# Output projection of a small audio tower: 32-bit operands over 128 and 64 inputs, or 16-bit high and low halves over 96 and 96

### What is the reference?

```
h = tok(x)                                                 # (128, 46, 192): patches times W, plus bias
h = h + attn(layernorm(h))                                 # causal attention within a clip, one head of 192
h = h + ffn(layernorm(h))
# ffn: router over 8 experts, top 2, low-rank additions to q, k and v; then 12 heads of 16 dimensions:
attn = softmax(einsum('bhqd,bhkd->bhqk', q, k) * scale)
out = einsum('bhqk,bhkd->bhqd', attn, v)
out = out.transpose(0, 2, 1, 3).reshape(b, s, d)           # d = 192
return out @ W_proj.T + b_proj                             # the projection that is changed
```

### Which lines change?

The projection is made as the other products are. Attention output and weights are split in 16-bit halves, and the 192 inputs are taken as 96 and 96. `oc` becomes one ScalarE copy of the high half (96 rows, both input halves), and a new VectorE operation `o2l` makes the low half; `pr` and the release of the transposes' bank wait for it. `pr` becomes six 16-bit matmuls per tile in place of two 32-bit ones. Two new operations split the weights, `prh` on ScalarE and `prl` on VectorE, each over 96 x 384 elements. `vb` uses the new layout of the weights, still in 32 bits.

```diff
+        w_pr = sb("w_pr", [HALF, 2, 2, D], F16)
...
-        o2T = o2T_flat.rearrange("p (a c) -> p a c", a=2)
+        o2T = o2T_flat.bitcast(F16).rearrange("p (a c) -> p a c", a=4)
...
+            def prh():
+                act.wait_ge(s_late, 16)
+                copy(w_pr[:, 0], late_w("pr", 2)[0:HALF], WS).then_inc(s_wh2, 1)
...
             def oc(p):
                 act.wait_ge(p_ot, p + 1)
-                for chunk, rows in enumerate((P, DB)):
-                    last = copy(o2T[0:rows, chunk, pair_cols(p)].rearrange("p (b q) -> p b q", b=2),
-                                bank("ot", p)[0:rows, P * chunk:P * (chunk + 1)].rearrange("p (b q) -> p b q", b=2)[:, :, 0:NT])
-                last.then_inc(s_o2T, 1)
+                copy(o2T_used(p, 0), ps_ot_used(p)).then_inc(s_o2h, 1)
...
             lateh("v2")
+            prh()
             ptc(1)
             xnh(3)
...
+            def prl():
+                dve.wait_ge(s_wh2, LATE_HIGH["pr"])
+                low(w_pr[:, 1], late_w("pr", 2)[0:HALF], w_pr[:, 0], WS, s_wl2)
...
+            def o2l(p):
+                dve.wait_ge(s_o2h, p + 1)
+                nc.vector.tensor_tensor(o2T_used(p, 1), ps_ot_used(p), o2T_used(p, 0), ALU.subtract).then_inc(s_o2T, 1)
...
             latel("v2")
+            prl()
             xnl(3)
...
             mx2(4)
+            o2l(0)
             sh(3)
             p2l(2)
+            o2l(1)
             sh(4)
             fin(0)
             p2l(3)
...
             p2l(4)
             mx2(5)
             sh(5)
+            o2l(2)
             rc_(3)
             mx2(6)
             rc_(4)
             sh(6)
             mx2(7)
+            o2l(3)
             sh(7)
             fin(1)
             p2l(5)
+            o2l(4)
             p2l(6)
             rc_(5)
             on(5)
             p2l(7)
             rc_(6)
             on(6)
+            o2l(5)
             rc_(7)
             on(7)
             fin(2)
+            o2l(6)
             fin(3)
+            o2l(7)
             fin(4)
             fin(5)
...
             def pr(t):
                 t0, n = TILES[t]
                 pe.wait_ge(s_o2T, (t0 + n - 1) // PT + 1)
                 bank_free(pe, "pr", t)
-                for chunk, rows in enumerate((P, DB)):
-                    last = mm(bank("pr", t)[0:n, 0:D], o2T[0:rows, chunk, tile_cols(t)], late_w("pr", 2)[0:rows, chunk, :],
-                              start=chunk == 0, stop=chunk == 1)
+                if t == 0:
+                    pe.wait_ge(s_wl2, LATE_LOW["pr"])
+                for chunk in range(2):
+                    last = split_product(bank("pr", t)[0:n, 0:D], [o2T[0:HALF, 2 * chunk + part, tile_cols(t)] for part in range(2)],
+                                         [w_pr[:, part, chunk, :] for part in range(2)], chunk == 0, chunk == 1)
                 last.then_inc(p_pr, 1)
```

More of the change, by code:

```diff
@@ L42 @@
 DT = 2 * DA
+HALF = D // 2
 BACK = 64
@@ L347, in audio_tower @@
         p_ot = sem("o2_transposed")
+        s_o2h = sem("o2T_high")
         s_o2T = sem("o2T_ready")
@@ L420, in audio_tower @@
         TWINS = [("ga", w_ga, WS), ("qk", w_qk, QS), ("v2", w_v2, WS)]
-        LATE_HIGH = {"ga": 1, "qk": 2, "lora": 4, "v2": 5}
-        LATE_LOW = {"ga": 2, "qk": 4, "lora": 6, "v2": 8}
+        LATE_HIGH = {"ga": 1, "qk": 2, "lora": 4, "v2": 5, "pr": 6}
+        LATE_LOW = {"ga": 2, "qk": 4, "lora": 6, "v2": 8, "pr": 9}
         def p2T_used(p, part):
@@ L428, in ps_p_used, with o2T_used, ps_ot_used @@
             return two_banks("p", p)[:, :, 0:3 * P].rearrange("p a (b q) -> p a b q", q=SLOT)[..., 0:NT]
+        def o2T_used(p, part):
+            return o2T[0:HALF, part:4:2, pair_cols(p)].rearrange("p a (b q) -> p a b q", b=2)
+        def ps_ot_used(p):
+            return bank("ot", p)[0:HALF, 0:2 * P].rearrange("p (a b q) -> p a b q", a=2, b=2)[..., 0:NT]
         def scores2(p):
@@ L1163, in fin @@
                 dve.wait_ge(s_h2b, t + 1)
-                nc.vector.scalar_tensor_tensor(out=h2b[0:n, t, :], in0=bank("pr", t)[0:n, 0:D], scalar=1 / VS,
+                nc.vector.scalar_tensor_tensor(out=h2b[0:n, t, :], in0=bank("pr", t)[0:n, 0:D], scalar=1 / (VS * WS),
                                                in1=h2b[0:n, t, :], op0=ALU.mult, op1=ALU.add).then_inc(s_fin, 1)
@@ L1374, in vb @@
                 bank_free(pe, "vb", 0)
-                for chunk, rows in enumerate((P, DB)):
-                    last = mm(bank("vb", 0)[:, 0:D], late_w("b_v")[0:rows, chunk:chunk + 1].to_broadcast([rows, P]),
-                              late_w("pr", 2)[0:rows, chunk, :], start=chunk == 0, stop=chunk == 1)
+                for chunk in range(2):
+                    last = mm(bank("vb", 0)[:, 0:D], late_w("b_v")[0:HALF, chunk:chunk + 1].to_broadcast([HALF, P]),
+                              late_w("pr", 2)[0:HALF, chunk, :], start=chunk == 0, stop=chunk == 1)
                 last.then_inc(p_vb, 1)
@@ L1545, in ot @@
                 bank_free(pe, "ot", p)
-                nc.tensor.transpose(bank("ot", p)[:, 0:ROWS], o2[0:ROWS, p, 0:DA], ident[0:ROWS, 0:ROWS])
-                nc.tensor.transpose(bank("ot", p)[0:DB, P:P + ROWS], o2[0:ROWS, p, DA:D], ident[0:ROWS, 0:ROWS]).then_inc(p_ot, 1)
+                for chunk in range(2):
+                    last = nc.tensor.transpose(bank("ot", p)[0:HALF, P * chunk:P * chunk + ROWS],
+                                               o2[0:ROWS, p, HALF * chunk:HALF * (chunk + 1)], ident[0:ROWS, 0:ROWS])
+                last.then_inc(p_ot, 1)
             def pr(t):
@@ L1728 @@
              "wv": twins(a["L0_attn_Wv"]), "ga": twins(w_ga), "b_gate": rows(a["L0_ffn_b_gate"]),
-             "b_qk": b_qkv[qk_order].reshape(3, P).T, "b_v": twins(b_v), "qk": twins(w_qkv[qk_order].T),
+             "b_qk": b_qkv[qk_order].reshape(3, P).T, "b_v": halves(b_v), "qk": twins(w_qkv[qk_order].T),
              "lora": lora[:, np.concatenate([qk_order, v_order])], "v2": twins(w_qkv[v_order].T),
-             "pr": twins(a["L0_ffn_W_proj"].T), "b_pr": rows(a["L0_ffn_b_proj"])}
+             "pr": halves(a["L0_ffn_W_proj"].T), "b_pr": rows(a["L0_ffn_b_proj"])}
     early = np.ascontiguousarray(np.concatenate([parts[name] for name, _ in EARLY], axis=1))
```

### What does the profiler show before the change?

The page is one execution under the profiler, slowest core; times in us unless marked ns, Lnnn a source line. Parts: engine busy times, 40 slices in busy tenths (PEclk is TensorE's granted clock), DMA queues, the critical chain, the costliest instruction groups (busy, mean ns, idle before and its releaser), DMA issues.

```text
span 115.5 us, 2901 instructions; the slowest of 8 cores (109.8 to 115.5 us)
## 1 busy us (share of the span) xinstructions
PE 97.6 (85%) x1096; PEld 84.6 (73%) x1096; DVE 75.0 (65%) x202; ACT 55.2 (48%) x137; POOL 43.6 (38%) x87
## 2 busy tenths in 40 slices
PE   4987999196589999999979989679397959999991
PEld 4976998194578999898968867649295849598740
DVE  0055728386699993889876939993088646924951
ACT  4245621654777246461874219462067732744220
POOL 7996043178922045899650370003003030700000
PEclk9999999999999999999999999999999996555999
DMA  2999999999910000000043731559714990310022
GB/s 37 260 227 245 270 313 214 215 210 220 347 49 3 0 3 6 3 1 0 6 136 90 119 71 44 165 56 151 100 54 110 133 149 6 78 38 0 6 68 60
DMA packets 11516, 12.29 MB, mean 106 GB/s; under 512 B 4373, under 2 KB 9687, under 8 KB 11375
## 3 DMA queue, kind: packets, MB, share of 16 engines
q1 hardware_dynamic: 11503, 12.11, 46.7%
HBM read 9.81 MB, written 2.30 MB: 105 GB/s over the span
## 4 chain that ended last, share of the span: by engine, by line
PE 35%; DMA 34%; SPq 12%; ACT 8%; DVE 6%; issue 3%; ACTq 0%; DVEq 0%
DMA raw<-x 18%; DMA raw<-qk_scratch 14%; PE ps L1324 7%; SPq L483 6%; PE ps L1316 4%; PE ps L1554 3%; PE ps L1318 3%; PE ps L1317 3%; PE ps L1523 3%; PE ps L1511 2%; ACT xn L769 2%; ACT qk L791 2%; SPq L444 2%; DMA qk_scratch<-qk 2%; DVE o L1157 2%
## 5 line engine op out<-in xcount | busy, mean ns | idle before, releaser
L1316 PE MATMUL ps<-w_tok,xs 120*128 120x192 f16 (+1 forms) x72 | 17.7, 246 | 4.3 <-DVE xs L962 3.6
L1318 PE MATMUL ps<-w_tok,xs 120*128 120x192 f16 (+1 forms) x72 | 17.7, 246 | 0.0
L1317 PE MATMUL ps<-w_tok,xs 120*128 120x192 f16 (+1 forms) x72 | 17.7, 246 | 0.0
L655 POOL TENSOR_TENSOR o<-raw,rc 46x192 f32<-46x192 f32 x10 | 5.1, 508 | 26.3 <-DVE rc L1147 25.8
L704 ACT ACTIVATE xs<-raw 120x512 f16<-120x512 f32 (+1 forms) x18 | 10.3, 606 | 8.8 <-DMA raw<-x 8.8
L962 DVE TENSOR_TENSOR xs<-raw,xs 120x512 f16<-120x512 f32 (+1 forms) x12 | 9.3, 791 | 4.6 <-ACT xs L704 4.5
L704 ACT ACTIVATE xs<-ps 128x552 f16<-128x552 f32 (+2 forms) x24 | 7.7, 367 | 7.9 <-PE ps L1547 4.6
L1316 PEld LDWEIGHTS ps<-w_tok,xs 120*128 120x128 f16 (+1 forms) x72 | 7.3, 102 | 5.3 <-issue 3.5
L627 POOL TENSOR_TENSOR xs<-raw,xs 120x512 f16<-120x512 f32 x6 | 7.4, 1244 | 8.3 <-ACT xs L704 8.3
L1127 DVE TENSOR_REDUCE mx<-ps 110x12 f32<-110x552 f32 x8 | 5.7, 710 | 5.6 <-PE ps L1511 5.6
L1139 DVE TENSOR_TENSOR xs<-ps,xs 128x552 f16<-128x552 f32 x8 | 5.7, 728 | 4.4 <-ACT xs L704 4.4
(11 more groups left out here) (151 smaller groups left out, 280.9 us busy)
## 6 DMA issues: line engine op xcount, KB each, us to landing
raw<-x SPq DMA_DIRECT2D x3, 720.0 KB, 18.4
raw<-x SPq DMA_DIRECT2D x6, 240.0 KB, 9.0
late<-late_in SPq DMA_DIRECT2D x1, 1294.5 KB, 25.6
w_raw<-w_tok_in SPq DMA_DIRECT2D x3, 360.0 KB, 6.3
raw<-qk_scratch SPq DMA_DIRECT2D x8, 103.5 KB, 5.4
early<-early_in SPq DMA_DIRECT2D x1, 800.0 KB, 12.3
qk_scratch<-qk SPq DMA_DIRECT2D x4, 192.0 KB, 2.7
raw<-x SPq DMA_DIRECT2D x1, 540.0 KB, 23.3
```

The source lines that it names most:

```text
L1316: mm(dst, stat[0], mov[0], start=start, stop=False)
L1317: mm(dst, stat[0], mov[1], start=False, stop=False)
L1318: return mm(dst, stat[1], mov[0], start=False, stop=stop)
```

### How fast was the old version?

| | us |
|---|---|
| median of 3 runs | 116.34 (116.15 to 116.86) |
| the profiled execution, its own time | 117.26 |
| span of its slowest core (core 2) | 115.5 |
| spans of cores 0 to 7 | 112.4, 113.9, 115.5, 114.1, 113.3, 111.5, 109.8, 113.7 |
| mean granted TensorE clock of cores 0 to 7 | 0.967, 0.970, 0.956, 0.931, 0.970, 0.968, 0.983, 0.955 |

### What was expected?

From 90 us, slowest core 2 was bound by TensorE, half that time at half clock, then VectorE and last projections. Its terms, 0.75 + 0.6 - 0.2 - 0.75, gained 0.4 us, ending near 115.1; forecast 116.2 us, range 115.1 to 117.7.

### Did it help?

New time over old: 1.032, so slower.

The changed kernel took 120.66 us (median of 4 runs, 119.27 to 121.76) against 116.6 us for the kernel before: ratio 1.032, 95% interval 1.017 to 1.048. Ratios with an interval leave out executions in which the clock of one die fell behind; where too few others were left, the medians of all executions are given, and no interval.

The account below looks back on a forecast made before the run.

Parts of the forecast that it names:

- the list of costs: Prediction's costs: weight splitting, counted as 0.2 us, and the larger one, the low half of pair 2's place.
- the splitting of the weights: Dense stretch: adds about 0.45 us each to ScalarE and VectorE, counted as 0.2 us of cost.
- the low half of pair 2 ahead of the reciprocal of pair 3: VectorE's list: reciprocal and operations behind it move back some 1.7 us on core 2, 1.3 us on core 1.
- the prediction's sum for such a core: Core 1, full clock: loses 1.3 and 0.2 us, gains 0.6 at the end, going from 113.9 to 114.8 us.
- The wait that was seen: VectorE at pair 2's low half, waiting for ScalarE's copy: reciprocal of pair 3 comes 1.3 us later on core 1.
- the further wait at the low half of pair 3: VectorE ahead of pair 7's subtraction: the low half of pair 3 waits again; no size given.
- the second tile's projection gains there: pr(1) on core 2, TensorE at half clock: shorter 16-bit projection gains 0.75 us.
- took the rest as swallowed: Core 2: of some 1.7 us delay only 0.75 counted; if half-clock TensorE swallows the stall, it ends at 115.0 us.
- a gain of 0.4 us in the end: Core 2, the slowest: 0.75 + 0.6 - 0.2 - 0.75 = 0.4 us gained, ending near 115.1 us.
- The end: Last two projections, pr(4) and pr(5): gain 0.9 us, some 0.3 given back for low halves, 0.6 remaining.
- The sum: Gains less costs per core: core 2 gains 0.4 us to near 115.1; core 1 goes from 113.9 to 114.8.

### Why was the prediction wrong?

It forecast 116.2 us and no measurable change, within 115.1 to 117.7 us. The kernel took 120.66 us, 3.2% more than before.

**The main cause.** The low halves of the attention output stand in VectorE's list at places where they hold up others, and they were made the operation that frees the bank of the transposes. The low half of pair 0 stands behind a reduction that itself follows the scores of pair 4; until it is done, the transposes of pair 2 can't have their bank, and TensorE stands for 1.26 or 1.45 us. The low half of pair 2 stands ahead of the reciprocal of pair 3 and waits 1.31 us for ScalarE, and that of pair 3 waits another 0.30 us. From the start of pair 4's maximum to that of its subtraction passed 3.44 us in place of 1.92, and between the subtractions of pairs 5 and 7 passed 5.09 in place of 3.46. With three lines moved, and every engine doing the same work, the two stretches took 2.17 and 3.70 us and the kernel 1.002 of the time before (0.995 to 1.010).

**The step that failed: the list of costs.** The prediction counted two costs, the splitting of the weights (0.2 us) and the low half of pair 2 ahead of the reciprocal of pair 3, and none between the start of that stage and there. It missed that the semaphore that frees the transposes' bank had passed from a ScalarE copy, long done, to a VectorE operation further down the list. That wait adds 1.52 us to its stretch on every core. On cores at full clock from there to the last operation, the kernel took 2.0 us more, where the prediction's sum for such a core was 0.9 (1.3 and 0.2 lost, 0.6 gained); this wait, 1.35 us net of what came back just behind it, is more than the difference. It could have been found ahead: the list of banks gives the first pair's transposes and the third pair's probabilities the same bank 6. It does not reach every core in full: in the kernel before, three cores, at full clock until then, already stood 1.4 to 1.7 us a little later for the load of pair 5's q and k, and on the one core of the changed kernel that stayed at full clock there, the wait for the bank took the place of the wait for the load.

**The wait that was seen was rightly sized at full clock.** A reciprocal of pair 3 that comes 1.3 us later was forecast for a core at full clock, and 1.29 us was measured (2.31 us after the subtraction of pair 5 in place of 1.02); the further wait at the low half of pair 3, 0.30 us, was named. From the subtraction of pair 5 to the reciprocal of pair 5 such a core lost 1.1 us net. For the slowest core, at half clock, the prediction priced the wait at 0.75 us, as much as the second tile's projection gains there, and took the rest as swallowed, with a gain of 0.4 us in the end. The traces leave that open, since no core of the changed kernel had its half clock at the same place. The nearest took 9.2 us from the subtraction of pair 5 to the reciprocal of pair 5, the last 5.8 of them at half clock, where the three cores of before, at half clock all the way, took 10.0; the three of the changed kernel that were at half clock for longest, 14 us in place of 10, took 26.4 to 26.7 us from the maximum of pair 4 to the last operation, where those took 24.9 to 25.2. The 0.70 us that full-clock cores got back behind the subtraction of pair 7 is not the shorter projection's alone: a core at full clock with the 32-bit projection and the same waits took the same 2.89 us there.

**The end came as forecast, the weights' cost was not seen.** 0.6 us was expected at the end and 0.59 us came in the mean (0.71 at full clock), with the last two projections in 1.22 us in place of 2.10. The weights' 0.2 us can't be found, though the two operations took 0.51 and 0.56 us: the maximum of pair 2, the start of the last stage, came 0.13 us later in the mean, within a spread of 3 us between cores, and on one chip it came at 82.2 us in the 32-bit kernel with the added operation, which splits no weights, and at 81.3 to 81.7 in the three that split them.

**The cores were carried over with their clocks.** The sum took the slowest core of before with its clock and the next one with its own. The mean core lost 2.35 us, which is near the 2.0 at full clock, but the slowest core of the changed kernel was another one, at a mean clock of 0.914 where the slowest of before had 0.956, and stood 3.5 us above it (119.0 against 115.5). So some 2 us of the loss are there at the same clock, and the rest stands beside the slowest core's lower clock. Whether the waits bring that about was not separated. On one chip the mean clock over all cores and executions was 0.977 for the kernel before, 0.971 with three operations moved, 0.965 and 0.961 with one of the waits left, and 0.928 with the low operation added to the 32-bit kernel at the change's places. That is the order that waits would give. But the two in the middle are of four executions each, and low clock also stands where no such wait is: between the subtractions of pairs 4 and 5 four cores of the changed kernel had some, and six with the three operations moved.

**What the change is worth without them.** With no low half at all, and so with a third of the products left out, it took 0.976 of the time before (0.966 to 0.986). So it is not the 16-bit projection that costs. With the 32-bit projection and only an operation of the low half's size in the same places the kernel took 1.071 of the time before (1.052 to 1.090), more than twice the loss of the change. Beside that kernel, the change has the shorter projection and one ScalarE copy in place of two, and these make up for over half of what the low operation costs at those places. At good places the low halves cost little enough that the change is neither a gain nor a loss: 1.002 with them, and 0.976 without them and without their third of the products.

### What carries over to other kernels?

When a result gets a second writer or reader on another engine, look up everything that was released by the first one, the reuse of its PSUM bank above all, and not only the consumer of the data; a bank wait can stand in the profile as "issue", with no releaser named. An operation added to an engine that takes its list in order can cost several times its length by its place (0.34 us long here, 1.26 us for moving one): put it behind the last operation that doesn't need what it waits for, and ahead of the first one whose buffer it frees. Time between named operations, laid side by side over all cores, showed 0.01 us of spread where the kernel's own time showed per cents.

### What did the runs show of the hardware?

VectorE ran its list strictly in order: for 1.31 us it stood at one operation, and the next, a reciprocal that in the kernel before had waited 0.28 us for its input at full clock, ran only behind it. The Trainium skill says so in "PSUM — Partial Sum Buffer", section "Engine vs sequencer instructions", where the queues of ScalarE, VectorE and GpSimd are called strict FIFO, and the traces agree.

What the lower clock costs, and where it falls, varies from core to core. The 32-bit kernel with the added operation lost 7.1%, with 1.5 and 1.7 us in the two stretches, 2.5 us between them and 2.3 us in the last one, and the same operations in other places lost 2.3%. Between the subtractions of pairs 4 and 5 all eight cores of the first were at half clock for a while (granted 0.61 to 0.77), six of the second, and four of the changed kernel, which took 7.3 to 7.9 us for what its others did in 5.13 or 5.14. Core 4 of the 32-bit kernel ran at 1.2 GHz from 108 to 116 us while TensorE was busy for 7.50 of these 8.10 us.

Whether a wait costs its length depends on what ends last behind it. A wait of 1.45 us for a PSUM bank ahead of the transposes of pair 2 took the place of one of 1.4 to 1.7 us for a load, where the clock had been full until then, and one of 1.26 us passed on whole where it had not.
